# Routing weights inside the expert loop, a ScalarE table load and a SyncE wait in other places

## The edit

The five small VectorE stages behind the routing weights (`scores_again`, `pick`, `weigh`: 9 instructions) leave their place before the expert loop and stand at the head of its steps 4, 5 and 6; their temporaries are in SBUF and no longer in PSUM, and the sum over two picked scores is an add of two columns. SyncE waits for the scattered rows before the first load of its address registers and not after it. ScalarE's first Silu, which brings the table load, stands after the last late copy before the loop and not after the fourth late tile.

```diff
+        score = sb("score", [P, T, E])
+        picked = sb("picked", [P, T, TOPK])
...
-        score = route[:, 0:T * E].rearrange("p (t e) -> p t e", e=E)
-        pick_val = route[:, T * E:T * E + T * TOPK * E].rearrange("p (t k e) -> p t k e", k=TOPK, e=E)
-        picked = route[:, 384:384 + T * TOPK].rearrange("p (t k) -> p t k", k=TOPK)
-        den_ps = route[:, 416:416 + T]
...
             sp.wait_ge(tile_src_done, 1)
+            for r in range(KEEP):
+                sp.wait_ge(rows_put[r], 16 * TOPK * T // KEEP)
+            sp.wait_ge(pads_put, 16)
...
-                if isinstance(n, int) and n == 0:
-                    for r in range(KEEP):
-                        sp.wait_ge(rows_put[r], 16 * TOPK * T // KEEP)
-                    sp.wait_ge(pads_put, 16)
...
                 late_hidden(z)
-                if z == 3:
-                    nc.scalar.activation(silu_first[:, :], half_tgf[:, :], ACT.Silu)
                 if z < NB - 1:
                     late_copy(z - 1)
+            nc.scalar.activation(silu_first[:, :], half_tgf[:, :], ACT.Silu)
...
             def scores_again():
-                chain(nc.vector.tensor_scalar(score, exp_neg[:, :, :], 1.0, None, ALU.add))
-                chain(nc.vector.reciprocal(score, score))
+                chain(nc.vector.tensor_scalar(score[:, :, :], exp_neg[:, :, :], 1.0, None, ALU.add))
+                chain(nc.vector.reciprocal(score[:, :, :], score[:, :, :]))
             def pick():
-                chain(nc.vector.tensor_tensor(pick_val, hot[:, :, :, :],
-                                              score.unsqueeze(2).to_broadcast([P, T, TOPK, E]), ALU.mult))
-                chain(nc.vector.tensor_reduce(picked, pick_val, AX_X, ALU.add))
+                chain(nc.vector.tensor_tensor(hot_val[:, :, :, :], hot[:, :, :, :],
+                                              score[:, :, :].unsqueeze(2).to_broadcast([P, T, TOPK, E]), ALU.mult))
+                chain(nc.vector.tensor_reduce(picked[:, :, :], hot_val[:, :, :, :], AX_X, ALU.add))
             def weigh():
-                chain(nc.vector.tensor_reduce(den_ps, picked, AX_X, ALU.add))
-                chain(nc.vector.tensor_scalar(den_ps, den_ps, ROUTE_EPS, None, ALU.add))
-                chain(nc.vector.reciprocal(den_ps, den_ps))
-                chain(nc.vector.tensor_scalar(den[:, :], den_ps, tgate[:, 1:2], None, ALU.mult))
+                chain(nc.vector.tensor_tensor(den[:, :], picked[:, :, 0], picked[:, :, 1], ALU.add))
+                chain(nc.vector.tensor_scalar(den[:, :], den[:, :], ROUTE_EPS, None, ALU.add))
+                chain(nc.vector.reciprocal(den[:, :], den[:, :]))
+                chain(nc.vector.tensor_scalar(den[:, :], den[:, :], tgate[:, 1:2], None, ALU.mult))
...
             def expert_step(j, k, i):
+                if isinstance(j, int) and j == 4:
+                    scores_again()
+                if isinstance(j, int) and j == 5:
+                    pick()
+                if isinstance(j, int) and j == 6:
+                    weigh()
...
-            scores_again()
-            pick()
-            weigh()
             expert_loop(dve, expert_step)
```

More of the change, by code:

```diff
@@ L1238, in scores_again @@
             def scores_again():
-                chain(nc.vector.tensor_scalar(score, exp_neg[:, :, :], 1.0, None, ALU.add))
-                chain(nc.vector.reciprocal(score, score))
+                chain(nc.vector.tensor_scalar(score[:, :, :], exp_neg[:, :, :], 1.0, None, ALU.add))
+                chain(nc.vector.reciprocal(score[:, :, :], score[:, :, :]))
             def pick():
-                chain(nc.vector.tensor_tensor(pick_val, hot[:, :, :, :],
-                                              score.unsqueeze(2).to_broadcast([P, T, TOPK, E]), ALU.mult))
-                chain(nc.vector.tensor_reduce(picked, pick_val, AX_X, ALU.add))
+                chain(nc.vector.tensor_tensor(hot_val[:, :, :, :], hot[:, :, :, :],
+                                              score[:, :, :].unsqueeze(2).to_broadcast([P, T, TOPK, E]), ALU.mult))
+                chain(nc.vector.tensor_reduce(picked[:, :, :], hot_val[:, :, :, :], AX_X, ALU.add))
             def weigh():
-                chain(nc.vector.tensor_reduce(den_ps, picked, AX_X, ALU.add))
-                chain(nc.vector.tensor_scalar(den_ps, den_ps, ROUTE_EPS, None, ALU.add))
-                chain(nc.vector.reciprocal(den_ps, den_ps))
-                chain(nc.vector.tensor_scalar(den[:, :], den_ps, tgate[:, 1:2], None, ALU.mult))
-                nc.vector.tensor_tensor(weight[:, :, :], picked, den[:, :].unsqueeze(2).to_broadcast([P, T, TOPK]),
+                chain(nc.vector.tensor_tensor(den[:, :], picked[:, :, 0], picked[:, :, 1], ALU.add))
+                chain(nc.vector.tensor_scalar(den[:, :], den[:, :], ROUTE_EPS, None, ALU.add))
+                chain(nc.vector.reciprocal(den[:, :], den[:, :]))
+                chain(nc.vector.tensor_scalar(den[:, :], den[:, :], tgate[:, 1:2], None, ALU.mult))
+                nc.vector.tensor_tensor(weight[:, :, :], picked[:, :, :], den[:, :].unsqueeze(2).to_broadcast([P, T, TOPK]),
                                         ALU.mult).then_inc(weights_done, 1)
```

## The program it belongs to

```python
def reference(x, ctx_1024, g_xattn, g_ffn, ...):        # x: 2 x 1024 x 256, float32
    x = x + tanh(g_xattn) * cross_attention(layernorm(x), ctx_1024)      # 16 heads, 64 keys
    return x + tanh(g_ffn) * moe(layernorm(x))

def moe(x):                                             # 2048 tokens, D=256, E=8, F=192, TOP_K=2
    scores = sigmoid(x @ W_gate_router)
    sel = top_k(scores + expert_bias, 2)
    w = scores[sel] / (scores[sel].sum(-1) + 1e-20)
    shared = silu(x @ Wg_s) * (x @ Wu_s) @ Wd_s
    routed = [silu(x @ Wg[e]) * (x @ Wu[e]) @ Wd[e] for e in sel]
    return shared + sum(w * routed)
```

## Where the time went without the edit

| what | us |
|---|---|
| time, median (lowest, highest) | 302.36 (300.89, 303.67) |
| the profiled execution: time, span | 300.89, 299.1 |
| PE busy over the span | 274.5 (92%) |
| DVE busy over the span | 237.4 (79%) |
| ACT busy over the span | 160.6 (54%) |
| PE, DVE busy in 186 to 197 us (handover) | 11.00, 8.14 of 11.00 |
| PE, DVE busy in 197 to 205 us (loop fills) | 6.88, 6.27 of 8.00 |
| PE, DVE busy in 205 to 225 us (loop) | 20.00, 15.68 of 20.00 |
| PE, DVE busy in 225 to 277 us (loop) | 51.58, 37.94 of 52.00 |

### Its profile

The page is one execution under the profiler, slowest core; times in us unless marked ns, Lnnn a source line. Parts: engine busy times, 40 slices in busy tenths (PEclk is TensorE's granted clock), DMA queues, the critical chain, the costliest instruction groups (busy, mean ns, idle before and its releaser), DMA issues.

```text
span 299.1 us, 6560 instructions
## 1 busy us (share of the span) xinstructions
PE 274.5 (92%) x1746; PEld 246.4 (82%) x1747; DVE 237.4 (79%) x691; ACT 160.6 (54%) x414; POOL 172.5 (58%) x234
## 2 busy tenths in 40 slices
PE   1999988999999999999996678989999999999993
PEld 1988767998897998989886667879999898999882
DVE  0688989899899789989989576958777676776675
ACT  1471475656765556574553344645565555556721
POOL 8012225777758886887866776665854434445340
PEclk9999999999999999999999997999999999999998
DMA  6989997123369999953121112223354334346796
GB/s 187 361 266 333 281 277 216 32 82 104 105 172 278 293 264 304 294 146 108 36 70 55 57 71 101 86 57 88 102 161 124 109 96 118 111 129 173 244 324 235
DMA packets 45007, 49.74 MB, mean 166 GB/s; under 512 B 3929, under 2 KB 41651, under 8 KB 44979
## 3 DMA queue, kind: packets, MB, share of 16 engines
q1 hardware_dynamic: 39938, 39.37, 47.3%
q0 software_dynamic: 3408, 8.46, 8.4%
q10 hardware_dynamic: 1632, 1.57, 1.6%
HBM read 21.67 MB, written 28.64 MB: 168 GB/s over the span
## 4 chain that ended last, share of the span: by engine, by line
PE 46%; DVE 27%; issue 9%; DMA 6%; SPq 5%; POOL 3%; ACT 3%; DVEq 0%; POOLq 0%; ACTq 0%
PE bank L1402 5%; PE scores_ps L1402 5%; PE bank L1404 5%; PE bank L1403 5%; PE scores_ps L1404 4%; PE scores_ps L1403 4%; DVE row_max L1150 4%; DVE probs L1156 4%; DVE row_sum L1140 3%; DVE pT_lo L1133 3%; PE bank L1599 3%; DMA expert_b<-n_L_ffn_expert_bias_dram 3%; SPq L448 2%; PE scores_ps L1439 2%; DMA AB_free<-routed_dram 2%
## 5 line engine op out<-in xcount | busy, mean ns | idle before, releaser
L702 POOL DMA_INDIRECT routed_dram<-probs,sct_idx x39 | 38.3, 982 | 46.5 <-ACT probs L915 45.4
L652 POOL TENSOR_TENSOR probs<-probs,row_inv 128x1024 f32<-128x1024 f32 x16 | 30.5, 1909 | 26.0 <-DVE row_inv L1144 25.9
L616 POOL DMA_INDIRECT rows_dram<-xn,slot_i x32 | 32.0, 1000 | 13.0 <-issue 10.2
L1402 PE MATMUL bank<-AB_hi,pT_hi 128*128 128x256 f32 x128 | 37.0, 289 | 2.4 <-DVE pT_lo L1133 2.4
L1404 PE MATMUL bank<-AB_hi,pT_lo 128*128 128x256 f32 x128 | 35.8, 279 | 0.0
L1403 PE MATMUL bank<-AB_lo,pT_hi 128*128 128x256 f32 x128 | 35.7, 279 | 0.0
L771 ACT ACTIVATE probs<-probs 128x1024 f32<-128x1024 f32 x16 | 17.0, 1060 | 29.9 <-DVE probs L1156 29.9
L1402 PE MATMUL scores_ps<-AB_hi,xnT_hi 128*128 128x512 f32 x64 | 26.9, 420 | 3.0 <-DVE xnT_lo L1126 2.8
L1402 PEld LDWEIGHTS bank<-AB_hi,pT_hi 128*128 128x128 f32 x128 | 24.1, 188 | 3.0 <-issue 2.9
L1404 PE MATMUL scores_ps<-AB_hi,xnT_lo 128*128 128x512 f32 x64 | 25.3, 396 | 0.0
L1403 PE MATMUL scores_ps<-AB_lo,xnT_hi 128*128 128x512 f32 x64 | 25.3, 395 | 0.0
(11 more groups left out here) (248 smaller groups left out, 872.1 us busy)
## 6 DMA issues: line engine op xcount, KB each, us to landing
rows_dram<-pad_rows SPq DMA_DIRECT2D x10, 1040.0 KB, 17.8
rows_dram<-pad_rows SPq DMA_DIRECT2D x8, 780.0 KB, 12.4
AB_free<-routed_dram SPq DMA_DIRECT2D x8, 512.0 KB, 6.0
probs<-rows_dram SPq DMA_DIRECT2D x30, 130.0 KB, 2.1
raw_buf<-in_L_ffn_Wg_dram SPq DMA_DIRECT2D x8, 192.0 KB, 2.6
raw_buf<-in_L_ffn_Wu_dram SPq DMA_DIRECT2D x8, 192.0 KB, 2.8
out_dram<-x_sb ACTq DMA_DIRECT2D x6, 256.0 KB, 2.5
pT_hi<-rows_dram SPq DMA_DIRECT2D x9, 130.0 KB, 2.1
```

Of the source, the lines that this page charges most:

```text
L616: nc.gpsimd.indirect_dma_start(rows_dram[:, :], bass.IndirectOffsetOnAxis(ap=slot_i[:, t, k:k + 1], axis=0), xn2[:, t % KEEP, :], None).th ...
L652: nc.gpsimd.tensor_tensor(pr, pr, row_inv[:, :].unsqueeze(2).to_broadcast([P, H, KV]), ALU.mult).then_inc(norm_done, 1)
L702: nc.gpsimd.indirect_dma_start(routed_dram[:, :], bass.IndirectOffsetOnAxis(ap=sct_idx[(k - 2) % (2 * RING)][:, 0:1], axis=0), y_sb[ks][:, ...
L1402: nc.tensor.matmul(out_ap, a_hi, b_hi, start=first, stop=False)
```

## Expected

The prediction took TensorE to set the time from the handover to the end of the expert loop. Its terms, 0.7 + 0.4 + 0.4 + 0.1 = 1.6 us lost, gave 304.1 us, between 302.3 and 306.0.

## Timing with the edit

The kernel now needs 0.95% more time.

The changed kernel takes 305.45 us (median of 12 runs, 303.02 to 307.30) against 302.74 us for the kernel before (12 runs, 300.10 to 303.95). The ratio is 1.0095, with a 95% interval of 1.0065 to 1.0125: 2.9 us slower, between 2.0 and 3.8 (the two medians differ by 2.7). The profiled execution has a span of 304.1 us (before: 299.1).

The account below looks back on a forecast made before the run.

Parts of the forecast that it names:

- Nothing is gained where the stages stood: Before the loop: stages ran 191.64 to 195.09 us, then VectorE idled 2.39 us awaiting ScalarE's high part; removing them gains nothing.
- The table load just fits into ScalarE's 1.5 us of idle time: Before the loop's first copy: load with Silu takes about 1.5 us, ScalarE has 1.52 us idle; cost 0 to 0.1 us.
- The later gather is covered: At the handover: SyncE's register load delays the first gather by at most 1.8 us, covered before TensorE's first tile at 196.8.
- TensorE has no gap later in the loop in which to regain the loss: Expert loop after the stages: TensorE, busy 20.00 of 20.00 us, cannot regain the 1.6 us, up to 2.3, lost.
- The stages took 3.4 us; as 1.3, 0.9 and 1.1 us they now stand ahead of the low part: Loop steps 4, 5 and 6: the moved stages keep their total of 3.4 us, split as 1.3, 0.9 and 1.1 us.
- The term of 0.7 + 0.4 + 0.4 = 1.5 us: TensorE's loss in steps 4, 5 and 6: about 0.7 us beyond 0.6 slack, then about 0.3 to 0.5 us each.
- the forecast of 1.6 us: Whole kernel: loop losses 0.7 + 0.4 + 0.4 plus 0.1 sum to 1.6 us, up to 2.3 if waits don't overlap.
- the range: Whole kernel time: between 302.3 and 306.0 us around 304.1; chances faster 0.04, same 0.69, slower 0.27.

## Review

### Why the prediction was right in its direction and range, and short in its sum

The kernel became 2.9 us slower (2.0 to 3.8) because nine small VectorE instructions, moved from a place where VectorE had time into three steps of the expert loop, delay the low part that TensorE waits for. In the traces about a third of the delay is their own work; the rest is VectorE waiting for GpSimd, since their operands moved from PSUM to SBUF at the same time. From the low part of tile 4 to that of tile 10 the loop needed 12.65 us before and 17.02 after: 4.4 us more. With GpSimd's adds cut to one column it was 1.6 us more, and the time was that of the kernel before (+0.2 us, -0.9 to +1.3). With the stage operands in PSUM, in slightly other places, it was 2.2 us more (302.70 us in time), and with the same places and the operands in SBUF 3.9 us more (305.29 us).

- **Nothing is gained where the stages stood: right.** VectorE's idle time before its first low part grew from 2.39 to 4.55 us, and the loop did not start earlier.
- **The table load just fits into ScalarE's 1.5 us of idle time: right.** First low part 2.31 us after the last `lhT` copy, before and after. With the table load and SyncE's wait moved alone, the kernel took 301.59 us, ratio 0.9981 (0.9949 to 1.0013) to the kernel before.
- **The later gather is covered: right.** It went out 0.46 us later relative to its addresses, and the kernel with the table load and the wait moved alone shows no cost in the time.
- **TensorE has no gap later in the loop in which to regain the loss: right in the pair of traces, not shown beyond it.** From tile 10 to tile 38 both kernels need the same, 61.95 and 61.85 us. But with the table load and the wait moved alone it was 63.23 us, and with the stages put back ahead of the loop 62.86, with waits of 1.1 and 0.7 us for a gather, and no loop that was late by the stages had these.
- **The step that failed: "The stages took 3.4 us; as 1.3, 0.9 and 1.1 us they now stand ahead of the low part".** They stand as 1.8, 1.4 and 2.2 us. The prediction carried durations measured with PSUM operands over to instructions whose operands the diff puts in SBUF, next to a GpSimd that adds tiles in SBUF in just these steps. The term of 0.7 + 0.4 + 0.4 = 1.5 us was mis-sized by that: by the starts of TensorE's products the three steps grew by 1.4, 1.4 and 1.6 us. Its arithmetic holds for the durations that it took: with GpSimd's adds cut to one column the stages took 1.2, 0.9 and 1.2 us, the three steps grew by 0.9, 0.3 and 0.6, and the stretch from tile 4 to tile 10 by 1.56 us. So the forecast of 1.6 us was 1.3 us short of the 2.9 measured, and the range held it because it was wide, not because the wait for GpSimd was foreseen.

The mechanism of the stretching is read from pairs of rows. In the changed kernel a sum over 128x128 took 0.80 us where it takes 0.23 with the short adds, and ended 0.09 us behind a pair of GpSimd's adds; the final product took 0.66 us and ended 0.06 us behind the last pair; and an instruction that stands in both kernels, the scatter index of one column, took 0.80 us instead of 0.21 under a pair. With the stages put back ahead of the loop but left in SBUF, an add of 128x16 took 1.76 us and ended within 0.05 us of the end of GpSimd's subtractions, while a reciprocal and a reduction under the same subtractions kept their 0.95 and 0.42 us; the kernel then still lost 1.4 us (0.3 to 2.5), 1.2 us of it ahead of the loop. The Trainium skill, page "SBUF — State Buffer", section "Who interferes with whom", says that VectorE and GpSimd share one pair of SBUF ports, that a VectorE instruction with two SBUF inputs, or a copy or `tensor_scalar` in a two-port mode, meets GpSimd there, that the one who comes second waits for the other's whole instruction, and that `tensor_reduce` never contends. By that rule the traces agree, apart from the scatters below, on each kind of instruction: `tensor_scalar` from SBUF to SBUF 0.80 us against 0.28 from SBUF to PSUM, product of two SBUF tiles 1.57 against 0.43, reduction 0.42 in all.

What stays open: the traces lose more than the times. The stretch grew by 4.4 us where the time grew by 2.9, by 2.2 where it grew by 1.1, and by 1.6 where it grew by 0.2. A part may lie in the trace that is compared with. From tile 4 to tile 38 the kernel before took 74.60 us, but the two others without stages in the loop took 75.69 and 76.07, with the waits for a gather; the changed kernel's 78.87 us is 4.3, 3.2 and 2.8 us above these. So a late loop may save a wait that an early one has; whether the kernel before has it in its other executions, one trace can't say. The tail gives next to nothing back: from the low part of tile 38 to the end of the span it takes 19.47 us before, 19.26 after, and 19.30 with the table load and the wait moved alone. Also open is what GpSimd's scatters do: in the changed kernel a product of two SBUF tiles took 0.97 us and a sum over 128x16 0.63 us though both started inside the record of a scatter and not of an add (the second ended 0.11 us behind it), while with the adds cut short a product inside a scatter kept 0.42 us.

### What to carry to other kernels

A duration belongs to an instruction together with the memory of its operands and with what GpSimd does at that time; when a diff moves a small temporary from PSUM to SBUF, price it anew, above all where GpSimd works on SBUF beside it. Work moved out of an idle stretch of an engine into a fuller one can be a loss even if both show spare time on average, as here: what counts is how far the next product's operand is ahead of its consumer (0.6 us here), not the engine's busy share (15.68 of 20 us). Where the place must stay, the operands can go back to PSUM: two kernels that differ only in this took 305.29 us with scores and denominator in SBUF and 302.70 with them in unused columns of the PSUM bank that VectorE reads next (2.6 us by the medians, 2.3 by the ratios).

### What the runs showed of the hardware that was not expected

- Size hardly matters for the price of a blocked VectorE instruction: operations over 128x16 took 1.76, 0.85 and 0.63 us where they take 0.17 to 0.27 us unhindered, and one over 128x1 took 0.80 us for 0.21. Where the end can be matched, it is that of GpSimd's instruction (2.4 us for each 128x1024 subtraction, 0.7 us for each 128x256 add).
- GpSimd's indirect DMA instructions, 1.00 us each, give no clear picture. A product of two SBUF tiles inside one kept 0.42 us where the adds were cut short; with whole adds three stage instructions that started inside one were long (0.97, 0.63 and 0.85 us), and so was a scatter index (0.46 for 0.21); the last three ended 0.08 to 0.11 us behind it.
- `RECIPROCAL` from SBUF to SBUF was never stretched: 0.95 us for 128x128 in each of the five kernels that have it. In one of them it ran wholly under a subtraction of GpSimd, in the four others beside a scatter.
- The wait goes both ways: a pair of GpSimd's adds that came just behind a product of two SBUF tiles took 1.62 us instead of 1.42 to 1.47.
